# Newton steps once per four units and a later context stage in an attention and expert layer

### What does this kernel compute?

```python
scores = jnp.einsum('bhqd,bhkd->bhqk', Q, K) * scale      # 16 heads, d = 8, 2048 x 2048
attn = jax.nn.softmax(scores, axis=1)                     # over h
context = jnp.einsum('bhqk,bhkd->bhqd', attn, V)
out = context.transpose(0, 2, 1, 3).reshape(B, S, D_MODEL) @ Wo.T + bo
...
out = out + jnp.where(sel[:, None], y * wmean, 0)         # 8 experts, top 2, and a shared one
```

### What does the change do?

One Newton step now covers four units (128x512, the whole bank of sums, in place), at every fourth step. The multiplication moves from u-1 to u-4, and each one also waits for the Ln of u-1. The context moves from u-2 to u-6, in two halves of 16 matmul calls (eight heads each) around the shared scores; then own scores, then the sum. The exponentials have eight buffers, four of which share room with the projected parts of the first stage, and the values are fetched later. A `wait` with a constant count of zero or less issues nothing.

```diff
-EBUF = 4
+EBUF = 8
...
-        r0 = sb("r0", [P, 2, P])
+        r0 = sb("r0", [P, QS, P])
         ex = sb("ex", [P, EBUF, 2048])
+
+        parts_room = ex[:, 4:8, :].bitcast(BF16).rearrange("p b n -> p (b n)")
...
-        z_sum_of = ps_z[:, 0:P]
-        newton_of = ps_z[:, P:2 * P]
-        r_of = ps_z[:, 2 * P:3 * P]
+
+
+        def z_of(k):
+
+            return ps_z[:, P * (k % QS):P * (k % QS) + P]
...
-                    wait(sp, s_pv, u - QS)
-                    stage_v(kt, i2)
+
+                    if not isinstance(u, int) or u > 0:
+                        wait(sp, s_pv, u - 2 * QS)
+                        stage_v(KT - 1 if first and i2 == 0 else kt - 1, 1 - i2)
...
-            def rough_reciprocal(u, par):
+            def rough_reciprocal(u, k):
 
                 act.wait_ge(s_z, u + 1)
-                wait(act, s_r, u - 1)
-                act.activation(ln_z[:, par, :], z_sum_of, ACT.Ln).then_inc(s_ln, 1)
+                act.activation(ln_z[:, k % 2, :], z_of(k), ACT.Ln).then_inc(s_ln, 1)
                 act.wait_ge(s_ln, u + 1)
-                act.activation(r0[:, par, :], ln_z[:, par, :], ACT.Exp, scale=-1.0).then_inc(s_rr, 1)
+                act.activation(r0[:, k % QS, :], ln_z[:, k % 2, :], ACT.Exp, scale=-1.0).then_inc(s_rr, 1)
...
                 if exists(u - 1):
-                    rough_reciprocal(u - 1, (j - 1) % 2)
-                if first and j == 1 and not (isinstance(qb, int) and qb == 0):
-                    context_out(u - 2, qb - 1)
+                    rough_reciprocal(u - 1, j - 1)
+                if first and j == QS + 1 and not (isinstance(qb, int) and qb == 0):
+                    context_out(u - 2 - QS, qb - 1)
...
-            def reciprocal(u, par):
-
-                dve.wait_ge(s_rr, u + 1)
-                dve.scalar_tensor_tensor(newton_of, z_sum_of, -1.0, r0[:, par, :],
-                                         ALU.mult, ALU.mult).then_inc(s_nw, 1)
-                dve.wait_ge(s_nw, u + 1)
-                dve.scalar_tensor_tensor(r_of, newton_of, 2.0, r0[:, par, :],
-                                         ALU.add, ALU.mult).then_inc(s_r, 1)
-
-            def probabilities(u, j):
-
-                r = r_of.unsqueeze(1).broadcast_to([P, H, P])
-                dve.wait_ge(s_r, u + 1)
-                e = ex[:, j % EBUF, :].rearrange("p (h n) -> p h n", n=P)
+            def reciprocals(u):
+
+                dve.wait_ge(s_rr, u + QS)
+                rough = r0[:, :, :].rearrange("p k n -> p (k n)")
+                dve.scalar_tensor_tensor(ps_z[:, :], ps_z[:, :], -1.0, rough, ALU.mult, ALU.mult
+                                         ).then_inc(s_nw, QS)
+                dve.wait_ge(s_nw, u + QS)
+                dve.scalar_tensor_tensor(ps_z[:, :], ps_z[:, :], 2.0, rough, ALU.add, ALU.mult
+                                         ).then_inc(s_r, QS)
+
+            def probabilities(u, k):
+
+                if k % QS == 0:
+                    dve.wait_ge(s_r, u + QS)
+                r = z_of(k).unsqueeze(1).broadcast_to([P, H, P])
+                e = ex[:, k % EBUF, :].rearrange("p (h n) -> p h n", n=P)
                 dve.tensor_tensor(e, e, r, ALU.mult).then_inc(s_p, 1)
...
                 if exists(u + 1):
                     max_over_heads(u + 1, (j + 1) % 2)
-                if exists(u - 1):
-                    reciprocal(u - 1, (j - 1) % 2)
-                    probabilities(u - 1, j - 1)
-                if first and j == 1 and not (isinstance(qb, int) and qb == 0):
+                if exists(u - QS):
+
+                    dve.wait_ge(s_ln, u)
+                    if j % QS == 0:
+                        reciprocals(u - QS)
+                    probabilities(u - QS, j - QS)
+                if first and j == QS + 1 and not (isinstance(qb, int) and qb == 0):
                     finish(qb - 1)
...
-            reciprocal(UNITS - 1, 1)
-            probabilities(UNITS - 1, UNITS - 1)
+            reciprocals(UNITS - QS)
+            for u in range(UNITS - QS, UNITS):
+                probabilities(u, u)
...
-            def context(u, k, opens, qb, pair):
+            def context(u, k, opens, qb, pair, part=None):
...
                 s = k % QS
-                for i in range(4):
+                for i in range(4) if part is None else range(2 * part, 2 * part + 2):
                     for jj in range(4):
                         h = 4 * jj + i
                         ins = pe.matmul(ps_c[32 * jj:32 * jj + 32, P * s:P * s + P],
                                         v_st[:, (k // QS) % 2, h, :],
                                         ex[:, k % EBUF, P * h:P * h + P],
                                         start=False, stop=True, skip_group_check=True)
-                ins.then_inc(s_pv, 1)
+                if part != 0:
+                    ins.then_inc(s_pv, 1)
 
             def z_sum(u, k):
                 pe.wait_ge(s_quad, u + 1)
-                wait(pe, s_p, u)
+                wait(pe, s_p, u - QS + 1)
                 for h in range(4):
-                    ins = pe.matmul(z_sum_of, ident[:, :],
+                    ins = pe.matmul(z_of(k), ident[:, :],
                                     sum4[:, k % 2, P * h:P * h + P], start=(h == 0), stop=(h == 3))
                 ins.then_inc(s_z, 1)
...
                 later = first and not (isinstance(qb, int) and qb == 0)
+                opens = first and j == QS + 2
+                past = u - QS - 2
+
+                halves = exists(past) and not opens
                 shift(u, j)
+                if halves:
+                    context(past, j - QS - 2, False, qb, pair, 0)
                 if exists(u + 1):
                     pe.wait_ge(s_e2, u + 1)
                     scores(j + 1, 2)
                     pe.wait_ge(s_e3, u + 1)
                     scores(j + 1, 3).then_inc(s_sc, 1)
-                if later and j == 2:
+                if halves:
+                    context(past, j - QS - 2, False, qb, pair, 1)
+                if later and opens:
                     project(qb - 1)
                 if exists(u + 2):
                     pe.wait_ge(s_e01, u + 1)
                     own_scores(u0, j, 2, qb, pair)
                 if exists(u - 1):
                     z_sum(u - 1, j - 1)
-                if exists(u - 2):
-                    context(u - 2, j - 2, first and j == 2, qb, pair)
+                if exists(past) and opens:
+                    context(past, j - QS - 2, True, qb, pair)
```

More of the change, by code:

```diff
@@ L85, in layer_kernel @@
         ln_t = sb("ln_t", [P, 6, TT])
-        q_parts = sb("q_parts_sb", [P, PARTS, S], BF16)
-        k_parts = sb("k_parts_sb", [P, PARTS, S], BF16)
         rt = sb("rt", [P, 11, TT, E])
@@ L108, in layer_kernel @@
         ln_z = sb("ln_z", [P, 2, P])
-        r0 = sb("r0", [P, 2, P])
+        r0 = sb("r0", [P, QS, P])
         ex = sb("ex", [P, EBUF, 2048])
+        parts_room = ex[:, 4:8, :].bitcast(BF16).rearrange("p b n -> p (b n)")
+        q_parts = parts_room[:, 0:PARTS * S].rearrange("p (i n) -> p i n", i=PARTS)
+        k_parts = parts_room[:, PARTS * S:2 * PARTS * S].rearrange("p (i n) -> p i n", i=PARTS)
         kf, qf, rest = ex[:, 0, :], ex[:, 1, :], ex[:, 2:4, :]
@@ L324, in _ @@
                 two_tiles(qb, 0, True)
+                two_tiles(qb, 1, False)
                 store(qb - 1)
-                with sp.Fori(1, PAIRS) as pair:
+                with sp.Fori(2, PAIRS) as pair:
                     two_tiles(qb, pair, False)
+            sp.wait_ge(s_pv, UNITS - 2 * QS)
+            stage_v(KT - 1, 1)
             store(NB - 1)
@@ L477, in step @@
                 if exists(u - 1):
-                    rough_reciprocal(u - 1, (j - 1) % 2)
-                if first and j == 1 and not (isinstance(qb, int) and qb == 0):
-                    context_out(u - 2, qb - 1)
+                    rough_reciprocal(u - 1, j - 1)
+                if first and j == QS + 1 and not (isinstance(qb, int) and qb == 0):
+                    context_out(u - 2 - QS, qb - 1)
             blocks(act, step)
-            rough_reciprocal(UNITS - 1, 1)
+            rough_reciprocal(UNITS - 1, UNITS - 1)
             context_out(UNITS - 1, NB - 1)
@@ L864, in step @@
                     z_sum(u - 1, j - 1)
-                if exists(u - 2):
-                    context(u - 2, j - 2, first and j == 2, qb, pair)
+                if exists(past) and opens:
+                    context(past, j - QS - 2, True, qb, pair)
             blocks(pe, step)
             z_sum(UNITS - 1, BODY - 1)
-            for n in (2, 1):
+            for n in range(QS + 2, 0, -1):
                 context(UNITS - n, BODY - n, False, NB - 1, PAIRS - 1)
```

### Where does the old version spend its time?

The page is one execution under the profiler, slowest core; times in us unless marked ns, Lnnn a source line. Parts: engine busy times, 40 slices in busy tenths (PEclk is TensorE's granted clock), DMA queues, the critical chain, the costliest instruction groups (busy, mean ns, idle before and its releaser), DMA issues.

```text
span 1435.7 us, 38288 instructions
## 1 busy us (share of the span) xinstructions
PE 1222.9 (85%) x15776; PEld 823.0 (57%) x15776; DVE 1336.9 (93%) x1166; ACT 701.0 (49%) x1342; POOL 999.8 (70%) x808
## 2 busy tenths in 40 slices
PE   5998888888888888888888888888888888888886
PEld 3465555555555555555555555555555555555554
DVE  4547999999999999999998999999999999999996
ACT  2524555555555555555554555555554555555553
POOL 3506777777777777777776777777777777777774
PEclk9998999999999999999999999999999999999998
DMA  2410000000011000000011000000011000000000
GB/s 68 88 65 10 33 32 27 25 25 31 31 40 48 32 32 23 24 31 31 25 42 52 26 24 31 31 27 22 29 37 58 29 29 31 31 23 24 31 24 9
DMA packets 32979, 47.75 MB, mean 33 GB/s; under 512 B 14368, under 2 KB 18592, under 8 KB 32928
## 3 DMA queue, kind: packets, MB, share of 16 engines
q1 hardware_dynamic: 32352, 45.95, 9.3%
q10 hardware_dynamic: 576, 1.06, 0.3%
HBM read 26.03 MB, written 4.19 MB: 21 GB/s over the span
## 4 chain that ended last, share of the span: by engine, by line
PE 46%; ACT 24%; DVE 16%; issue 13%; DMA 1%; DVEq 0%; SPq 0%; ACTq 0%
PE context_bank L817 14%; ACT ex L476 13%; PE normalizers L827 13%; DVE mx L617 10%; PE scores L761 8%; ACT ex L470 8%; PE scores L791 5%; DVE ex L633 3%; ACT ex L473 2%; PE scores L743 1%; DVE normalizers L625 1%; PE scores L736 1%; DVE normalizers L622 1%; DMA x_sb<-x 1%; PE context_bank L725 1%
## 5 line engine op out<-in xcount | busy, mean ns | idle before, releaser
L633 DVE TENSOR_TENSOR ex<-ex,normalizers 128x2048 f32<-128x2048 f32 x256 | 585.3, 2286 | 8.8
L617 DVE TENSOR_REDUCE mx<-scores 128x128 bf16<-128x2048 f32 x256 | 584.5, 2283 | 7.9 <-PE scores L761 7.9
L385 POOL TENSOR_TENSOR hid<-ex 128x512 f32<-128x512 f32 x256 | 325.9, 1273 | 362.1 <-ACT ex L473 335.1
L761 PE MATMUL scores<-q_st,k_st 72*128 72x128 bf16 x4096 | 363.0, 222 | 174.7 <-ACT ex L476 139.4
L761 PEld LDWEIGHTS scores<-q_st,k_st 72*128 72x128 bf16 x4096 | 233.0, 98 | 386.3 <-ACT ex L470 137.3
L393 POOL TENSOR_TENSOR hid<-hid 128x512 f32<-128x512 f32 x256 | 326.6, 1276 | 20.1
L388 POOL TENSOR_TENSOR hid<-ex 128x512 f32<-128x512 f32 x256 | 324.3, 1267 | 0.0
L827 PE MATMUL normalizers<-hid,ident 128*128 128x128 f32 x2048 | 288.5, 284 | 5.1 <-DVE ex L633 5.1
L452 ACT ACTIVATE ln_z<-normalizers 128x128 f32<-128x128 f32 x256 | 71.1, 278 | 448.3 <-PE normalizers L827 448.3
L817 PE MATMUL context_bank<-ex,v_st 128*32 128x128 f32 x8192 | 278.4, 277 | 2.7 <-DVE ex L633 2.7
L791 PE MATMUL scores<-mx,neg_ident 128*128 128x512 bf16 x1024 | 267.8, 384 | 6.5 <-issue 3.0
(11 more groups left out here) (114 smaller groups left out, 271.4 us busy)
## 6 DMA issues: line engine op xcount, KB each, us to landing
k_st<-k_parts SPq DMA_DIRECT2D x64, 288.0 KB
v_st<-v_pad SPq DMA_DIRECT2D x64, 256.0 KB, 2.4
q_st<-q_parts SPq DMA_DIRECT2D x48, 96.0 KB
k_parts<-k_parts_sb SPq DMA_DIRECT2D x12, 128.0 KB, 2.2
q_parts<-q_parts_sb SPq DMA_DIRECT2D x12, 128.0 KB, 2.2
x_sb<-x SPq DMA_DIRECT2D x4, 256.0 KB, 5.9
out<-hid SPq DMA_DIRECT2D x4, 256.0 KB, 2.4
w_sb<-w ACTq DMA_DIRECT2D x1, 640.0 KB, 7.7
```

The lines of the kernel that those rows point to most:

```text
L385: pool.tensor_tensor(sum2[:, j % 2, 0, :], e[:, 1024:1536], e[:, 1536:2048], ALU.add).then_inc(s_pair, 1)
L617: dve.tensor_reduce(mx[:, par, :], all_heads(par), AX.X, ALU.max).then_inc(s_m, 1)
L633: dve.tensor_tensor(e, e, r, ALU.mult).then_inc(s_p, 1)
L761: ins = pe.matmul(dst[:, P * i:P * i + P], k_st[:, (k // QS) % 2, 4 * g + i, :], q_st[:, k % QS, 4 * g + i, :], start=(i == 0), stop=True, ...
```

### What were the times without the change?

| | |
|---|---|
| median of 3 executions | 1441.38 us (1433.74 to 1441.77) |
| profiled execution, its span | 1437.51 us, 1435.7 us |
| VectorE (DVE) busy | 1336.9 us, 93% |
| TensorE matmul (PE) busy | 1222.9 us, 85% |
| GpSimd (POOL) busy | 999.8 us, 70% |
| ScalarE (ACT) busy | 701.0 us, 49% |
| mean granted TensorE clock | 0.988 of full speed |
| ACT L452 (Ln) waiting for PE L827 (sum) | 340.7 us in 196 waits |

### What happened to the run time?

Change in run time: +1.2%.

The changed kernel took 1457.65 us (median of 4, 1455.63 to 1459.53) against 1441.58 us (median of 4). The ratio is 1.0125, with a 95% interval of 1.0088 to 1.0162: slower, where faster was forecast. The profiled execution has a span of 1453.8 us, against 1435.7 us.

What follows compares the result with a forecast made beforehand. The prediction took VectorE to bound the attention stage and summed 1441 - 77 (saving) + 38 (waits) + 6 (pipeline's fill) = 1408 us. It forecast 1406 us, 1372 to 1432 in 8 of 10 cases.

Steps and rivals of the forecast that it cites:

- The saving: VectorE's Newton pair for four units: 1.45 us, 0.36 per unit in place of 0.66, removing 77 us over 256 units.
- The waits: VectorE waiting for Ln and rough reciprocal: 0.4 to 0.55 us at Newton, 0.1 to 0.2 elsewhere, 38 us in all.
- The halves of context: TensorE's context in two halves around the shared scores: they fit where TensorE waited, with no term in the sum.
- way to the other side: TensorE gets a lower clock or delays shared scores 0.4 us per unit: 100 us, near 1470; slower by over 1%: 0.06.
- The pipeline's fill: Early on, filling the deeper pipeline leaves VectorE without three more multiplications, about 6 us.

### Why was the prediction wrong?

**The main cause.** The grouped Newton step saved 1.10 us of VectorE's time per four units, and VectorE lost the same 1.10 us in new waits, mostly for the newest unit's Ln and Exp: four units took 20.24 us before and after. On top of that the new rhythm makes TensorE pause behind each Newton pair, 1.0 to 1.2 us ahead of the sum and about 1 us behind it, and behind 14 of these pairs its clock fell to 1.2 GHz for a while, five times already after the first of the two pauses. These falls cost 18.7 us in the profiled execution. Matmuls of zeros in those pauses alone brought the kernel from 1457.65 to 1443.11 us (ratio to the kernel before 1.0023 in place of 1.0125), at an unchanged 20.24 us per four units. The last 5.5 us are a longer end, with four multiplications behind the last Newton pair.

**The saving.** The prediction took the Newton pair for four units at 1.45 us and the saving at 77 us: the right mechanism, slightly mis-sized. The pair took 0.700 us twice, starts 0.80 and 0.74 us apart, 1.54 us; it saved 64 x 1.10 = 70 us.

**The waits.** The prediction let the sum, its Ln and the rough reciprocal come at fixed times behind the maximum, so that VectorE waits some 0.6 us per four units, 38 us: the mechanism was right and its size was about half of what was measured, and this is the term that failed: with the saving 7 us too high, it turned a forecast gain into none. It put 0.4 to 0.55 us ahead of the pair and 0.1 to 0.2 us elsewhere. Measured were 0.62 ahead of the pair, and elsewhere 0.48: 0.19 and 0.15 for the Ln, 0.14 for the scores. Together that is 1.10 us, 64 x 1.10 = 70 us. That the wait ahead of the pair sets the pace is shown by two runs. With the pair freed of the wait for the Exp, four units took 19.91 us. With the sum moved ahead of the own scores in TensorE's order, so that Ln and Exp end earlier, four units took 19.80 us and the kernel 1419.33 us, ratio 0.9863. The two Ln waits ahead of single multiplications weighed less than their 0.34 us: in that last run they are gone, and the three intervals without a Newton pair take 13.64 us in place of 13.68, since VectorE waits for the shared scores in their place.

**The halves of context.** The prediction had them fit where TensorE waited, at no cost: nearly. TensorE's half ahead of the shared scores makes these late by 0.14 us for a VectorE that has no Newton operation in between: once in four units in the changed kernel, three times with the sum moved forward. (The prediction's way to the other side had 0.4 us in each unit.) With a Newton step in each unit this is hidden: the later context alone, with single Newton steps as before, took 1441.42 us, ratio 1.0018, 5.06 to 5.08 us per unit. Whether an interval would fall to 4.40 us without the half ahead of the scores is not shown: no run took it away from the grouped kernel.

**The clock.** A lower granted clock stood in the prediction only as the way to the other side, and with the wrong mechanism: a TensorE pressed further. It was the opposite. TensorE had not more to do (busy 1221.0 us, 1222.9 before) but longer pauses, and more work in them took the loss away. In the kernel before the pauses were mostly 0.5 to 0.6 us, one in every unit, and its clock was 1.00 from 400 to 761 us. The Trainium skill says in "TensorE: Matmul & The Clock Gate", section "Part 1: The HAM clock gate", that the gate goes by how busy the engine has been recently and that activity releases the throttle. The runs here agree: there were 14 falls in the changed kernel and none, block boundaries and the first intervals aside, with the pauses filled.

**The pipeline's fill.** The prediction had 6 us early on for filling the deeper pipeline: 5.5 us came at the end instead; the first ten intervals were even 1.0 us shorter than before.

**The range.** 1372 to 1432 us missed 1457.65. With the saving and the waits at their measured size the same sum gives 1441 - 70 + 70 + 6 = 1447, and with the clock's 18.7 us 1466. The profiled executions had 6.1 us of smaller gains (an earlier start, the first intervals, the block boundaries); the last 2 us lie within the spread of the executions.

### What carries over to other kernels?

When several small refinements are batched into one, the batch depends on its newest member: read from the timeline when that one is ready, counted from the event that sets the rhythm, and move its producer forward in the producing engine's order before batching (here one swap was worth 38 us, of which 64 x 0.44 = 28 us are in the rhythm). A batch also makes the rhythm uneven, and a TensorE that now has long pauses once in four units in place of short ones in each can lose clock in them: look at the pauses and not only at the busy share, which was 84% here and 85% before. Before moving an operand out of PSUM to lose a wait, look at what GpSimd does at that time.

### What did the runs show of the hardware?

- A VectorE multiplication with one input in PSUM left GpSimd's 128x512 additions at 1.27 us; with both inputs in SBUF most of the additions that started beside it took 3.2 to 3.4 us, while those already running kept 1.27 us; the multiplication itself took 2.54 us on the mean in place of 2.29 (up to 3.38), and the kernel went from 1457.65 to 1630.97 us. The Trainium skill names this in "SBUF — State Buffer", section "Who interferes with whom": a VectorE instruction with two SBUF inputs contends with a GpSimd instruction that reads SBUF. The trace agrees.
- Pauses of 1.0 to 1.2 us ahead of the sum and about 1 us behind it, on a TensorE that is busy for 84% of the span, were enough for the granted clock to fall, but only behind 14 of some 60 Newton pairs. What picks those isn't shown. With the later context and single Newton steps TensorE paused for 0.7 to 1.0 us in nearly every unit, and past the first eight intervals the clock didn't fall.
- The number of falls moved with small changes of the rhythm: 14 at 20.24 us per four units, 19 at 19.91 us with the pause ahead of the sum cut to 0.7 to 0.8 us, and 9 at 19.80 us with the pause behind the sum cut to some 0.6 us and the one ahead of it at 1.20 to 1.30 us. It doesn't follow the longest pause alone. So a gain or loss of this size has a part, here up to some 10 us, that the instructions' own times don't tell.
